# A scan stage that shares its y additions out anew, and an expert stage with another head

### What is the reference?

```python
def _L0_attn_ref(x, ...):
    ...
    dt = jax.nn.softplus(dt_raw * dt_w + dt_b)
    A = -jnp.exp(jnp.clip(A_log, -6.0, 6.0))
    dA = jnp.exp(dt[..., None] * A[None, None])
    dBx = dt[..., None] * Bs[:, :, None, :] * xc[..., None]

    def step(h, inp):
        dA_t, dBx_t, C_t = inp
        h = jnp.clip(dA_t * h + dBx_t, -10000.0, 10000.0)
        y = jnp.einsum('bds,bs->bd', h, C_t)
        return (h, y)
    ...

def _moe_forward(x, Wg, W1, W2, W3):
    ...
    scores = jax.nn.softmax(xt @ Wg.T, axis=-1)
    w, idx = jax.lax.top_k(scores, TOPK)
    w = w / (w.sum(axis=-1, keepdims=True) + 1e-20)
    cw = jnp.zeros((T, E), xt.dtype).at[jnp.arange(T)[:, None], idx].add(w)
    h = jax.nn.silu(jnp.einsum('td,ehd->teh', xt, W1)) * jnp.einsum('td,ehd->teh', xt, W3)
    out = jnp.einsum('teh,edh->ted', h, W2)
    return jnp.einsum('te,ted->td', cw, out)
```

### Which lines change?

For odd groups g, the time tile t = 2 goes to ScalarE (scaling into a third `part` tile) and GpSimd (addition) instead of VectorE, and its weighing goes from ScalarE to GpSimd. The counts of the semaphores follow. In the last batch's pass of the convolution stage, ranks and places of the batch before are computed after the second of four products (before: after all), and the wait for the rows to land moves to the expert stage, there before the weights are loaded and before the gather. The stores of the first three batches to the output move from the expert stage to the convolution stage. TensorE does filler matmuls into a free bank while the last batch is routed.

```diff
+        by_part = lambda g, t: t % 2 == 1 or (t == 2 and g % 2 == 1)
+        adds = lambda g, t: g // 2 * 3 + g % 2 * 2 + sum(not by_part(g, i) for i in range(t + 1))
+        parts = lambda g, t: g // 2 * 5 + g % 2 * 2 + sum(by_part(g, i) for i in range(t + 1))
...
@@ scalar
-                    if k % 2 and g:
+                    if k and g and by_part(g - 1, k):
                         scale_state(g - 1, k)
                     beside(b, q)
-                    if k % 2 and g + 2 < G:
+                    if (k == 3 or (k == 1 and g % 2 == 0)) and g + 2 < G:
                         weigh(g + 2, 2 + k // 2)
...
@@ vector
-                    if g and k % 2:
+                    if g and k % 2 and not by_part(g - 1, k - 1):
                         add_y(g - 1, k - 1)
...
@@ gpsimd
-                    if k % 2 == 0 and g + 2 < G:
-                        weigh(g + 2, k // 2)
+                    if (k % 2 == 0 or (k == 3 and g % 2)) and g + 2 < G:
+                        weigh(g + 2, (k + 1) // 2)
                     beside(b, q)
                     if k == 2 and g:
                         add_part(g - 1, 1)
+                    if k == 3 and g and by_part(g - 1, 2):
+                        add_part(g - 1, 2)
                     if k == 0 and g > 1:
                         add_part(g - 2, 3)
...
@@ conv_stage, sync
+            for b in range(B - 1):
+                at(sp, h_ready, 2 * b + 2)
+                sp.dma_start(out[b * T:(b + 1) * T, :].rearrange("(t p) d -> p t d", p=P), h[:, b, :, :]).then_inc(route.out_started, 16)
...
@@ conv_stage, tensor
-                if b:
-                    route.pe_ranks(pe, b - 1)
+                    if b and m == (MI - 1 if more else 1):
+                        route.pe_ranks(pe, b - 1)
...
@@ conv_stage, vector
+                    if b and not more and m == 1:
+                        route.dve_place(dve, b - 1)
...
-                if b:
+                if b and more:
                     route.dve_place(dve, b - 1)
...
@@ conv_stage, gpsimd
             route.pool_scatter(pool, B - 2)
-            pool.wait_ge(route.scattered, 16 * 2 * TT * (B - 1))
...
@@ expert_stage, sync
+            sp.wait_ge(route.scattered, 16 * 2 * TT * (B - 1))
...
@@ expert_stage, tensor
+            def keep_busy(n):
+
+                for _ in range(n):
+                    pe.matmul(bank[5][:, 0:P], ident[:, :], ident[:, :], start=True, stop=True)
+
+            keep_busy(12)
             route.pe_turn(pe, B - 1)
+            keep_busy(4)
             route.pe_logits(pe, B - 1)
+            keep_busy(16)
             route.pe_ranks(pe, B - 1)
...
+            keep_busy(80)
             pe.wait_ge(table_ready, 3)
             turn(0)
...
@@ expert_stage, gpsimd
-            pool.wait_ge(route.scattered, 16 * 2 * TT)
+            pool.wait_ge(route.scattered, 16 * 2 * TT * B)
```

More of the change, by code:

```diff
@@ L556, in scan_stage @@
         dtxT, w = sb("dtxT", [P, 2, TT, INNER]), sb("w", [P, 2, TT, INNER])
-        dA, part = sb("dA", [P, AHEAD, T]), sb("part", [P, 2, INNER])
+        dA, part = sb("dA", [P, AHEAD, T]), sb("part", [P, 3, INNER])
         hs, y = sb("hs", [P, 2, MI, T]), sb("y", [P, 2, TT, INNER])
@@ L579, in scan_stage @@
         state_bank = lambda g, t: bank[DB + (g * TT + t) % HB]
+        by_part = lambda g, t: t % 2 == 1 or (t == 2 and g % 2 == 1)
+        adds = lambda g, t: g // 2 * 3 + g % 2 * 2 + sum(not by_part(g, i) for i in range(t + 1))
+        parts = lambda g, t: g // 2 * 5 + g % 2 * 2 + sum(by_part(g, i) for i in range(t + 1))
+        parts_added = lambda g, t: parts(g, t) - 2 * (g // S + 1)
+        pool_weighs = lambda g: g // 2 * 5 + g % 2 * 2
+        act_weighs = lambda g: g // 2 * 3 + g % 2 * 2
         block = ctx.enter_context(nc.Block())
@@ L647, in turn_input @@
                 if c == 0:
-                    need(pe, w_pool, (g + 1) * 2)
-                    need(pe, w_act, (g + 1) * 2)
+                    need(pe, w_pool, pool_weighs(g + 1))
+                    need(pe, w_act, act_weighs(g + 1))
                 need(pe, hs_ready, g * MI + c - DB + 1)
@@ L657, in turn_state @@
                 need(pe, hs_ready, (g + 1) * MI)
[L658 to L661, removed]
+                old_g, old_t = (g * TT + t - HB) // TT, (g * TT + t - HB) % TT
+                if old_g >= 0 and by_part(old_g, old_t):
+                    need(pe, part_ready, parts(old_g, old_t))
+                elif old_g >= 0:
+                    need(pe, y_added, adds(old_g, old_t))
                 for c in range(MI):
@@ L667, in turn_y @@
                 if c == 0:
-                    need(pe, y_added, (n + 1) * (S * 2))
-                    need(pe, part_added, (n + 1) * (S - 1) * 2)
+                    need(pe, y_added, adds((n + 1) * S - 1, 3))
+                    need(pe, part_added, parts_added((n + 1) * S - 1, 3))
                     need(pe, allmax_ready, min(n + 2, B))
@@ L804, in scale_state @@
                 else:
-                    need(act, part_added, (b * (S - 1) + s - 2) * 2 + t // 2 + 1 if s > 1 else b * (S - 1) * 2)
-                    to = part[:, t // 2, :]
+                    before = g - 2 if t == 2 else g - 1
+                    need(act, part_added, parts_added(before, t) if before % S and before // S == b else parts_added(b * S - 1, 3) if b else 0)
+                    to = part[:, t - 1, :]
                 act.activation(to, state_bank(g, t)[:, :], ACT.Copy, scale=bc[:, b % 2, t, S + s:S + s + 1]).then_inc(part_ready, 1)
@@ L860, in _ @@
             for g in range(2):
-                for t in (2, 3):
+                for t in ((3,) if g else (2, 3)):
                     weigh(g, t)
@@ L870, in _ @@
                         decay(g + 1, k)
-                    if k % 2 and g:
+                    if k and g and by_part(g - 1, k):
                         scale_state(g - 1, k)
                     beside(b, q)
-                    if k % 2 and g + 2 < G:
+                    if (k == 3 or (k == 1 and g % 2 == 0)) and g + 2 < G:
                         weigh(g + 2, 2 + k // 2)
-            for t in (1, 3):
+            for t in (1, 2, 3):
                 scale_state(G - 1, t)
@@ L960, in add_y @@
                 else:
-                    need(dve, y_added, 2 * (g - 1) + t // 2 + 1)
+                    if by_part(g - 1, t):
+                        need(dve, part_added, parts_added(g - 1, t))
+                    else:
+                        need(dve, y_added, adds(g - 1, t))
                     dve.scalar_tensor_tensor(y[:, b % 2, t, :], state, factor, y[:, b % 2, t, :], ALU.mult, ALU.add).then_inc(y_added, 1)
@@ L1031, in _ @@
                     all_states(b, True)
-            for t in (0, 2):
-                add_y(G - 1, t)
+            add_y(G - 1, 0)
             for c in range(MI):
@@ L1053, in add_part @@
                     return
-                need(pool, part_ready, 2 * g + t // 2 + 1)
-                need(pool, part_added, (b * (S - 1) + s - 2) * 2 + t // 2 + 1 if s > 1 else 0)
-                pool.tensor_tensor(y[:, b % 2, t, :], y[:, b % 2, t, :], part[:, t // 2, :], ALU.add).then_inc(part_added, 1)
+                need(pool, part_ready, parts(g, t))
+                if by_part(g - 1, t):
+                    need(pool, part_added, parts_added(g - 1, t) if s > 1 else 0)
+                else:
+                    need(pool, y_added, adds(g - 1, t))
+                pool.tensor_tensor(y[:, b % 2, t, :], y[:, b % 2, t, :], part[:, t - 1, :], ALU.add).then_inc(part_added, 1)
             def weigh_x(n, m):
@@ L1083, in _ @@
             for g in range(2):
-                for t in (0, 1):
+                for t in ((0, 1, 2) if g else (0, 1)):
                     weigh(g, t)
@@ L1680, in __init__ @@
         self.before, self.place, self.pick = sb("before", [P, TT + 1, E]), sb("place", [P, TT, E]), sb("pick", [P, 2, TT, E])
+        self.scattered, self.out_started = nc.alloc_semaphore("s5_scattered"), nc.alloc_semaphore("s5_out_started")
         self.slotf, self.slots = sb("slotf", [P, 2, TT]), sb("slots", [P, B, 2, TT], I32)
@@ L1687, in begin @@
             sem("r_" + n) for n in ("stats", "var", "veps", "rstd_ready", "xn_ready", "copied", "xT_psum", "xT_ready", "l_psum"))
-        self.step, self.shifted, self.exped, self.counted, self.rank_psum, self.slots_ready, self.scattered = (
-            sem("r_" + n) for n in ("step", "shifted", "exped", "counted", "rank_psum", "slots_ready", "scattered"))
+        self.step, self.shifted, self.exped, self.counted, self.rank_psum, self.slots_ready = (
+            sem("r_" + n) for n in ("step", "shifted", "exped", "counted", "rank_psum", "slots_ready"))
         self.steps = 0
@@ L1881, in _ @@
             tiles, n = X.rearrange("(n p) c -> p n c", p=P), X.shape[0] // P // 8
+            out = K["out"]
             for i in range(8):
```

(17 more changed lines are left out.)

### What does the profiler show before the change?

How to read it: one execution, slowest core, us unless ns; L and a number is a source line. 1 busy time by engine, 2 the same in 40 slices (tenths; PEclk the granted TensorE clock), 3 DMA queues, 4 the chain that set the end, 5 groups by cost and what they waited for, 6 DMA issues and landing times. The chain is left out here.

```text
span 1902.5 us, 24967 instructions
## 1 busy us (share of the span) xinstructions
PE 1544.1 (81%) x8006; PEld 1170.1 (62%) x8006; DVE 1175.2 (62%) x2127; ACT 818.7 (43%) x1353; POOL 700.7 (37%) x578
## 2 busy tenths in 40 slices
PE   5999999995578797696786786575999863999997
PEld 3767676774256575675765552154777543888886
DVE  4788788776389998999996631045445423343433
ACT  4444344440569869679783131012322121232322
POOL 6353435343055755656775200000001122333332
PEclk9999999998779899899899797788999985999999
DMA  5433343331100000000000809912930028664221
GB/s 192 169 121 137 142 148 154 128 123 47 36 1 1 2 1 1 1 1 1 2 1 1 322 1 373 377 54 60 297 91 15 14 81 336 210 222 133 37 38 25
DMA packets 59030, 194.77 MB, mean 102 GB/s; under 512 B 9536, under 2 KB 36544, under 8 KB 41696
## 3 DMA queue, kind: packets, MB, share of 16 engines
q1 hardware_dynamic: 49120, 176.69, 25.4%
q0 software_dynamic: 9792, 16.60, 4.2%
HBM read 128.09 MB, written 65.18 MB: 102 GB/s over the span
## 5 line engine op out<-in xcount | busy, mean ns | idle before, releaser
L936 DVE TENSOR_TENSOR_SCAN s_hs<-s_dA,bank 128x512 f32<-128x512 f32 x256 | 301.4, 1204 | 13.2 <-ACT s_dA L795 8.6
L652 PE MATMUL bank<-ident,s_w 128*128 128x128 f32 x1024 | 173.2, 297 | 46.6 <-DVE s_hs L936 35.4
L663 PE MATMUL bank<-ident,s_hs 128*128 128x128 f32 x1024 | 171.6, 295 | 48.3 <-DVE s_hs L936 27.4
L1047 POOL TENSOR_TENSOR s_w<-s_dtxT,s_bc 128x512 f32<-128x512 f32 x128 | 133.1, 1042 | 154.2 <-PE bank L652 149.4
L663 PEld LDWEIGHTS bank<-ident,s_hs 128*128 128x128 f32 x1024 | 130.2, 152 | 81.1 <-DVE s_hs L936 46.8
L795 ACT ACTIVATE s_dA<-s_dt,s_neg_a 128x512 f32<-128x512 f32 x256 | 172.9, 713 | 8.9 <-DVE s_hs L936 8.9
L39 PE MATMUL bank<-s_w,s_xT 128*128 x702 | 172.1, 390 | 2.6 <-DVE s_hh L2338 1.3
L652 PEld LDWEIGHTS bank<-ident,s_w 128*128 128x128 f32 x1024 | 128.4, 152 | 68.3 <-DVE s_hs L936 41.5
L39 PE MATMUL bank<-xT,w_in_high 128*128 128x512 f32 x512 | 165.3, 398 | 2.9 <-DVE xT L343 2.0
L1056 POOL TENSOR_TENSOR s_y<-s_y,s_part 128x512 f32<-128x512 f32 x120 | 154.4, 1288 | 29.7 <-ACT s_part L807 29.3
L408 DVE SCALAR_TENSOR_TENSOR acc<-bank,taps,acc 128x511 f32<-128x511 f32 (+2 forms) x192 | 143.2, 746 | 25.9 <-ACT acc L297 21.3
(11 more groups left out here) (352 smaller groups left out, 2965.0 us busy)
## 6 DMA issues: line engine op xcount, KB each, us to landing
s_w<-expert_parts SPq DMA_DIRECT2D x16, 2176.0 KB, 12.3
s_W<-in_s_W SPq DMA_DIRECT2D x32, 1024.0 KB, 19.7
expert_rows<-s_pad SPq DMA_DIRECT2D x8, 2193.0 KB, 21.9
expert_low<-in_s_w SPq DMA_DIRECT2D x16, 1088.0 KB, 5.0
expert_parts<-expert_high SPq DMA_DIRECT2D x16, 1088.0 KB, 4.0
expert_parts<-expert_low SPq DMA_DIRECT2D x16, 1088.0 KB, 4.0
s_Wg<-in_s_Wg SPq DMA_DIRECT2D x16, 1024.0 KB, 20.8
w_in<-in_W_inT SPq DMA_DIRECT2D x4, 1024.0 KB, 7.1
```

The costliest lines, as they stand in the source:

```text
L652: mm = pe.transpose(input_bank(g, c)[:, t * P:(t + 1) * P], w[:, g % 2, t, c * P:(c + 1) * P], ident[:, :])
L663: mm = pe.transpose(state_bank(g, t)[:, c * P:(c + 1) * P], hs[:, g % 2, c, t * P:(t + 1) * P], ident[:, :])
L936: dve.tensor_tensor_scan(hs[:, g % 2, c, :], dA[:, (g * MI + c) % AHEAD, :], input_bank(g, c)[:, :], 0.0, ALU.mult, ALU.add).then_inc(hs_r ...
L1047: pool.tensor_tensor(w[:, g % 2, t, :], dtxT[:, b % 2, t, :], bc[:, b % 2, t, g % S:g % S + 1].broadcast_to([P, INNER]), ALU.mult).then_in ...
```

### How fast was the old version?

| what | value |
|---|---|
| time, median of 3 (lowest to highest) | 1907.85 us (1906.18 to 1908.68) |
| profiled execution: its own time, its span | 1904.4 us, 1902.5 us |
| busy over the span: TensorE, VectorE, ScalarE, GpSimd | 1544.1, 1175.2, 818.7, 700.7 us |
| busy from 750 to 800 us: TensorE, VectorE, ScalarE, GpSimd | 32.70, 45.88, 39.57, 35.36 us |
| busy from 800 to 850 us: TensorE, VectorE, ScalarE, GpSimd | 44.40, 46.19, 34.82, 28.22 us |
| ScalarE, scan stage: mean weighing (L814), mean scaling into `part` (L807) | 717 ns, 679 ns |
| chain: first expert tile's 18 matmuls from 1603.93 us, 12 matmuls from 1613.99 us | 6.44 us, 2.46 us |

### Did it help?

New time over old: 1.0042, so close to no change.

The changed kernel takes 1916.25 us (median of 7, 1913.32 to 1922.44) against 1907.85 us before (median of 7, 1906.15 to 1913.74): ratio 1.0042, 95% interval 1.0022 to 1.0063. It is 0.4% slower: clear of the noise, and inside the 2% within which two times count as the same.

A forecast was written before the change was run, and what follows sets the result against it. The prediction took VectorE to set the scan stage's pace, with TensorE holding it where projections run beside the scan. Gains of 14 (scan), 4 (scatter) and 5 us (fillers) summed to 23 us, giving 1885 us, range 1872 to 1897.

The forecast's parts named there:

- the 14 us that were forecast: Scan stage: of the 23 us (32 y additions of 0.727 us) taken off VectorE, 14 us counted as won.
- ScalarE swaps a weighing (717 ns) for a scaling (679 ns), which is nothing: Scan stage, every second group: ScalarE's exchange of one job for the other was taken to cost nothing.
- VectorE sets the pace of the scan stage: Scan stage, about 520 to 1035 us: over 160 us VectorE's 80 scans waited only 4.5 us in all.
- GpSimd's weighings late to TensorE, 1 us in every second group, and fillers at the low clock: Scan and expert head: 1 us each over 32 groups beyond the 23 won, plus slow fillers; about 1920 us, slower 0.05.
- 16 for the fillers: Expert head, slower case: 80 fillers run at the low clock and hold the first tile 16 us.
- 4 us from the third batch's earlier scatter: Convolution stage's end: scatter issued before the last two products and not awaited, so the expert stage starts sooner; 4 us.
- 5 us from filler matmuls: Expert head: fillers keep the clock up for turn, logits and first tile's products; 5 us, if they end before rows are gathered.

### Why was the prediction wrong?

The main cause of the measured loss is the order of work on ScalarE, not the amount of work on any engine. In each of the first three batches a scaling that was moved to ScalarE, tile t = 2 of state 7, stood behind a block of four Silus and two table loads; TensorE waited 3.15, 2.62 and 2.62 us for the bank that this scaling empties, and VectorE for TensorE. The groups of state 9 behind it took 11.3 to 12.0 us instead of 8.2 to 8.5, 9.8 us of the 11.9 us by which the scan got longer. With the addition of that one tile given back to VectorE in three batches (3 of 32) the scan took 487.6 instead of 497.6 us and the kernel 1907.31 us, ratio 0.9977 to the kernel before instead of 1.0042. With all 32 left where the change put them, but the Silu block issued one step later, behind the scaling, it took 488.3 us and the kernel 1906.49 us, ratio 0.9984 (0.9965 to 1.0003): the measured loss is gone.

The order explains the loss and not the whole miss. With it mended the scan was still 2.6 us longer than before (485.7 us), so the 14 us that were forecast there did not come either way.

**The step that failed: "ScalarE swaps a weighing (717 ns) for a scaling (679 ns), which is nothing".** The lengths were right, and the swap is nothing in ScalarE's busy time (818.7 us before, 816.3 after). But a weighing prepares a tile for two groups later, while a scaling empties one of three banks that TensorE turns through, and the third tile after it needs that bank. Where the queue of ScalarE holds 4.8 us of Silus and table loads, the one can stand behind them and the other can't. The page's share of busy time (43%) hides this.

**The second step that failed: VectorE sets the pace of the scan stage, so 14 of the 23 us taken off it are won.** An addition counts 0.64 us and not 0.727, since the next instruction starts before it ends (the addition of 986.28 us, 0.72 us long, is followed by a scan at 986.92 us): by this estimate 20.5 us for 32. In the second half of the last batch, where nothing goes beside the groups, it was gained in full, 5.12 instead of 5.76 us in every second group. VectorE's timeline there, before and after:

```profile
986.92 2.32 DVE L936 TENSOR_TENSOR_SCAN s_hs<-s_dA,bank 128x512 f32<-128x512 f32 x2
...
998.44 2.32 DVE L936 TENSOR_TENSOR_SCAN s_hs<-s_dA,bank 128x512 f32<-128x512 f32 x2
```

```profile
986.34 4.54 DVE L944 TENSOR_TENSOR_SCAN s_hs<-s_dA,bank 128x512 f32<-128x512 f32 x4
990.80 0.72 DVE L973 SCALAR_TENSOR_TENSOR s_y<-bank,s_bc,s_y 128x512 f32<-128x512 f32 x1
...
997.20 4.54 DVE L944 TENSOR_TENSOR_SCAN s_hs<-s_dA,bank 128x512 f32<-128x512 f32 x4
```

Two groups (eight scans) take 11.52 us before and 10.86 us after, 0.66 us less for one addition. The last batch as a whole is 3.4 us shorter. In the first three batches the last groups (state 15) took 7.9, 7.9 and 10.1 us instead of 6.1, 6.3 and 7.5 us, 5.9 us lost; with the 32 weighings back on ScalarE they took 6.4, 6.4 and 8.4 us, so 4.6 us of this came back. The other 42 groups without state 9 gave 0.4 us in all: what one group gained, another with side work lost again. Why, no run took apart. The waits, before and after, say who became late (total in us, times, longest):

```profile
PE bank L663 <- ACT s_part L807: 19.7, 8, 4.6
...
ACT s_part L807 <- POOL s_y L1056: 10.0, 15, 1.4
...
DVE s_hs L936 <- PE bank L663: 3.0, 5, 1.1
```

```profile
PE bank L670 <- ACT s_part L815: 25.4, 14, 3.2
...
ACT s_part L815 <- POOL s_y L1069: 24.4, 14, 2.8
...
DVE s_hs L944 <- PE bank L670: 9.7, 11, 1.9
...
PE bank L658 <- POOL s_w L1057: 5.7, 8, 1.0
```

TensorE waited long for ScalarE before as well, 19.7 us in all, but never in the groups of state 9; so the place tells more than the total.

**The way to a slower kernel that was named: GpSimd's weighings late to TensorE, 1 us in every second group, and fillers at the low clock, about 1920 us.** The late weighings are there with 5.7 us in 8 waits of TensorE, but with these weighings back on ScalarE the kernel still took 1914.47 us, ratio 1.0018 (0.9997 to 1.0039), and the groups of state 9 12.1 to 13.0 us. They are a share, not the main cause. That the measured 1916.25 us lies near 1920 is luck: the mechanism was another, and added up as written (32 less 23, plus 16 for the fillers, less 4 for the scatter) the terms give 1929 us. Nor is TensorE's clock by itself the cause: from 552 to 1022 us it was granted 0.93 of 2.4 GHz before and 0.89 after, and still 0.89 with the one tile given back, when the 10 us had returned.

**4 us from the third batch's earlier scatter, whose landing is no longer awaited: right, a little low.** The convolution stage is 5.7 us shorter (242.5 to 236.8 us); with the convolution's end and the expert head changed and the scan left as before, the kernel took 1905.02 us, ratio 0.9955 (0.9939 to 0.9971).

**5 us from filler matmuls "if the fillers end before the rows are gathered": not there.** The turn and the logits did run at the higher clock (granted 1.00 from 1575 to 1585 us; in the kernel before 0.50 from 1565 to 1575 us): the turn took 1.11 instead of 1.98 us and the logits 1.95 instead of 3.58 us. The 16 fillers behind them held the ranks 0.9 us, as VectorE had their input ready at 1590.27 us and the ranks' matmuls began at 1591.18 us. From the expert stage's start to the last scatter's issue it was 24.9 instead of 27.1 us. But the first tile's products ran at the lower clock all the same, since the rows came late. The chain of waits after has 8.28 us for the last scatter to land (7.49 before), 7.23 us for the gather (2.78 before), and then the products:

```profile
1602.05 8.28 DMA expert_rows<-s_rows,s_slots
...
1621.98 6.69 PE bank L39 x18
```

The last 80 fillers (two records for each), and two stretches behind them (the last three columns are the granted clock, the DMA engines' busy share and GB/s):

```profile
1591.77 18.11 PE L2218 MATMUL bank<-ident 128*128 128x128 f32 x160
```

```profile
1615.00:1620.00 5.00, 0.66 (x2) 0.29 (x2) 0.41 (x1) 0.38 (x1) 1.85 (x2) 0.50 1.01 420
1620.00:1625.00 5.00, 3.68 (x9) 2.75 (x10) 0.43 (x2) 0.38 (x1) 0.00 (x0) 0.50 0.95 396
```

The fillers met the condition: they ended at 1609.9 us, 8.4 us before the rows were there (1618.33), and the clock had fallen again by then, to 0.50 from 1615 us on. The products took 6.69 us (6.44 before). The 80 fillers took 18.1 us at the higher clock, more than the 16 us that were put down for the low one, but held nothing up. Over the profiles, the head took 43.1 to 44.9 us in its new form and 41.8 and 45.4 us in its old one: no gain to be seen.

Why the gather became slow can be read in part from where it stands beside the expert weights. The first gather and the issue of the third pair of weight loads, before and after:

```profile
1597.54 2.78 DMA s_xt<-expert_rows,s_xrow
...
1599.63 0.88 SPq L2188 DMA_DIRECT2D s_w<-expert_parts  x2
```

```profile
1611.10 7.23 DMA s_xt<-expert_rows,s_xrow
...
1610.66 0.88 SPq L2209 DMA_DIRECT2D s_w<-expert_parts  x2
```

Before, the first two gathers were issued ahead of these loads and landed in 2.78 and 3.00 us; the third and the fourth came behind them and took 6.73 and 6.82 us. With the scan part alone changed, which leaves the head as before, the second gather was issued only 0.2 us ahead of them and took 7.14 us; that head took 45.4 us. In the changed kernel these loads were issued 33.5 us after the stage's start and not 37.5 us, as the stores of the first three batches no longer stood ahead of the weights, and the first four gathers took 6.95 to 7.23 us. This fits a head that lost at the gather what it had won ahead of it; no run moved the loads alone, so the cause stays argued.

Summed up, the prediction had 14 + 4 + 5 = 23 us to win. The profiles show 11.9 us lost in the scan and 1.9 us behind it, 5.7 us won at the convolution's end, and nothing from the head.

### What carries over to other kernels?

Before work moves to an engine with idle time, look at what waits for it there and what stands ahead of it in that engine's queue: a job that frees a buffer may not queue behind a block of activations with table loads, even on an engine that is 43% busy. Read the gain from the stretch where nothing else goes on (here the second half of the last batch, in full) and the loss from the stretches with side work, group by group. Filler matmuls help only where they last until the awaited data are there: here they ended 8.4 us too early.

### What did the runs show of the hardware?

Two kinds of VectorE instruction are longer while GpSimd works beside them. The step-size instruction (dt from two SBUF tiles), before and after:

```profile
L903 DVE SCALAR_TENSOR_TENSOR s_dt<-s_pre,s_soft 128x512 f32<-128x512 f32 x12 | 12.4, 1072 | 0.0
```

```profile
L911 DVE SCALAR_TENSOR_TENSOR s_dt<-s_pre,s_soft 128x512 f32<-128x512 f32 x12 | 14.5, 1250 | 0.0
```

It got 17% longer on the mean, while the y additions, with one operand in a bank, kept their 727 to 729 ns. GpSimd's amount of work does not set this: with its 32 extra weighings back on ScalarE the mean was 1391 ns. What counts is what GpSimd does at that moment. In the kernel before, five of the twelve ran with GpSimd idle and took 667 to 684 ns, and three ran beside it from start to end and took 1756 to 1761 ns. The Trainium skill, "SBUF — State Buffer", section "Who interferes with whom", says that a VectorE instruction with two SBUF inputs contends with a GpSimd instruction that reads SBUF; the trace agrees, as the step-size instruction is hit and the y addition is not. A normalisation with one tile from SBUF (s2n_xn) took 399 to 402 ns with GpSimd idle and 941 to 1357 ns beside it.

A wait of TensorE of 2.62 us was followed by a granted clock of 0.60 on the mean of the next 3 us, by transpositions of 1.08 instead of 0.60 us and matmuls of 2.73 instead of 1.88 us, while after a wait of 1.22 us at the same place the clock stayed at 1.00 and four transpositions took 0.63 us. In the kernel before, two gathers of token rows issued ahead of a pair of expert weight loads landed in 2.78 and 3.00 us, two issued behind it in 6.73 and 6.82 us.
